# Pre-norm decoder layer, 64 sequence pairs on one core: half-array self mask behind the scores, float32 cross projections, merged high parts, FFN normalisation on GpSimd, new instruction lists

## The edit

- The self mask follows the self scores instead of preceding them. Its 64-row operands stand twice, on partitions 0 to 63 and 64 to 127, and the matmul for each of the two score banks uses one of the halves.
- The cross projections take float32 operands: the normalised input and the context are turned as float32, and two float32 matmuls replace six float16 ones. GpSimd's splits of these two inputs go away, and so does the split weight.
- ScalarE writes the high parts of queries and keys with one instruction instead of three, and GpSimd the low parts with one instead of two; the slots have a new layout for it and two buffers.
- The FFN's normalisation moves from VectorE to GpSimd. The moments and the inverse deviations have two buffers.
- The maxima are turned by an ordinary matmul into float32; the softmax sums go to the second score bank and have a semaphore of their own, so the reciprocal no longer waits for the mix.
- The lists of TensorE, ScalarE, VectorE and GpSimd are reordered; part of it only moves the point where a step begins. The set-up is reordered: the memory of the cross attention is cleared at the start, and the first moments come before the rest of the set-up.

```diff
+BLOCK = HEADS * SLOT + SLOT
+HIGH_STEP, LOW_STEP = BLOCK + DH, BLOCK - 2 * DH
...
-LAST_LAG = 7
+LAST_LAG = 8
...
-        "c_bfloat": packed(BF16, np.eye(128), future, np.tile(np.eye(SEQ), (1, 8)), shift_pick.reshape(SHIFT_ROWS, HPAIRS * 128)),
+        "c_bfloat": packed(BF16, np.eye(128), np.tile(future, (2, 2)), np.tile(np.eye(SEQ), (2, 8))),
+        "c_pick": packed(BF16, pick.reshape(SHIFT_ROWS, HPAIRS * TOK)),
...
-        moments = sb("moments", [128, 3, 2])
+        moments = sb("moments", [128, 2, 3, 2])
         var_eps = sb("var_eps", [128, 3])
-        rstd = sb("rstd", [128, 3])
+        rstd = sb("rstd", [128, 2, 3])
...
-            s.inputsT = sb(f"{n}_inputsT", [128, 2, 2, TOK], F16)
-            s.slots = sb(f"{n}_slots", [128, 2, HEADS, SLOT], F16)
+            s.inputsT = sb(f"{n}_inputsT", [128, 2, TOK], F16 if s.causal else F32)
+            s.slots = sb(f"{n}_slots", [128, 2, 2 * HIGH_STEP], F16)
...
+        def slot_block(s, u, a):
+            return s.slots[:, u, a * BLOCK:a * BLOCK + HEADS * SLOT]
+
...
+        def high_slots(s, u):
+            return slot_view(s, u, 0, HIGH_STEP)
+
+        def low_slots(s, u):
+            return slot_view(s, u, 2 * DH, LOW_STEP)
+
...
+            clear_cross()
+
...
             def split_low(p):
                 pool.wait_ge(A.high_ready, index(p, 1))
-                pool.tensor_tensor(A.slots[:, 0, :, 16:24], rot[:, 0], A.slots[:, 0, :, 0:8], ALU.subtract)
-                pool.tensor_tensor(A.slots[:, 1, :, 8:16], rot[:, 1], A.slots[:, 1, :, 0:8], ALU.subtract).then_inc(A.low_ready, 1)
+                pool.tensor_tensor(low_slots(A, p.u)[:, :, :, 0:DH], rot[:], high_slots(A, p.u)[:, :, :, 0:DH], ALU.subtract).then_inc(A.low_ready, 1)
...
             @for_live_pairs
+            def normalize_ffn(p):
+
+                t = later(p, LAG_FFN)
+                pool.wait_ge(rstd_ready, index(t, 1))
+                pool.tensor_scalar(normed[2][:], x_of(p), moments[:, t.u, 2, 0:1], rstd[:, t.u, 2:3], ALU.subtract, ALU.mult).then_inc(normed_ready[2], 1)
...
             @for_live_pairs
-            def split_cross(p):
-                pool.wait_ge(normed_ready[1], index(p, 1))
-                split_input(1, normed[1][:], B.inputs_turned, p)
-
...
-            @for_live_pairs
-            def split_context(p):
-                pool.wait_ge(context_loaded[p.u], half_count(p, 16))
-                split_input(3, context[:, p.u, :], B.inputs_turned, p)
...
             def step(at):
 
-                split_context(at(3))
                 add_rotation(at(1))
                 inverse_deviation(at(0))
                 split_low(at(1))
-                split_cross(at(3))
+                normalize_ffn(at(6))
+                split_ffn(at(6))
                 split_self(at(0))
+                add_out_bias(at(4))
                 hidden_low(at(7))
                 cross_low(at(3))
-                split_ffn(at(6))
-                add_out_bias(at(4))
-
-            run(step, {1: clear_cross, LAG_CROSS: lambda: pool.wait_ge(out_bias_ready, 1)})
+
+            run(step, {4: lambda: pool.wait_ge(out_bias_ready, 1)})
...
-            def high_parts(s, q, k):
-
-
-                act.activation(s.slots[:, 0, :, 0:16].rearrange("p h (r d) -> p h r d", d=DH),
-                               q.unsqueeze(2).broadcast_to([128, HEADS, 2, DH]), ACT.Copy)
-                act.activation(s.slots[:, 1, :, 0:8], k, ACT.Copy)
-                act.activation(s.slots[:, 1, :, 16:24], k, ACT.Copy).then_inc(s.high_ready, 1)
+            def high_parts(s, qk, p):
+
+                if p.first >= 2:
+                    act.wait_ge(s.slots_turned, index(p, -1))
+                act.activation(high_slots(s, p.u)[:, :, :, 0:2 * DH].rearrange("p a h (r d) -> p a h r d", d=DH),
+                               qk[:].unsqueeze(3).broadcast_to([128, 2, HEADS, 2, DH]), ACT.Copy).then_inc(s.high_ready, 1)
 
...
             def step(at):
 
-                turn_ffn_in(at(7))
-                exponent(B, at(5))
-                self_high(at(1))
-                self_values(at(1))
-                ffn_tanh(at(7))
-                take_shift(A, at(2))
-                take_stacked(A, at(1))
-                turn_cross_in(at(3))
                 exponent(A, at(2))
                 hidden_high(at(7))
+                turn_self_in(at(0))
                 cross_high(at(3))
                 cross_values(at(3))
-                turn_self_in(at(0))
                 take_shift(B, at(4))
                 take_stacked(B, at(3))
-
-            run(step, {LAG_CROSS: lambda: act.wait_ge(cross_cleared, 1)})
+                turn_ffn_in(at(6))
+                exponent(B, at(4))
+                self_high(at(0))
+                self_values(at(0))
+                take_shift(A, at(1))
+                ffn_tanh(at(6))
+                turn_cross_in(at(2))
+                take_stacked(A, at(0))
+
+            run(step, {3: lambda: act.wait_ge(cross_cleared, 1)})
...
+            all_moments(pair_at(0))
...
             def step(at):
 
-                all_moments(at(0))
+                all_moments_after_first(at(0))
                 maximum(A, at(2))
-                normalize(1, LAG_CROSS, at(3))
                 split_max(A, at(2))
-                ffn_gated(at(7))
-                normalize(0, 0, at(0))
+                normalize_cross(at(3))
                 invert(B, at(5))
                 scale_mixed(B, at(5))
+                ffn_gated(at(7))
+                normalize_self(at(0))
+                add_residual(B, at(5))
                 ffn_hidden(at(7))
-                add_residual(B, at(5))
-                normalize(2, LAG_FFN, at(6))
                 add_qk_bias(at(3))
                 maximum(B, at(4))
                 split_max(B, at(4))
...
                 rotate(at(0))
                 add_residual(A, at(2))
 
-            run(step, {1: late_setup, LAG_CROSS: add_up_out_bias})
+            run(step, {1: spread_value_bias, 2: add_up_out_bias, 3: late_setup})
...
             @for_live_pairs
             def turn_cross(p):
+                pe.wait_ge(normed_ready[1], index(p, 1))
+                pe.wait_ge(context_loaded[p.u], half_count(p, 16))
+                if p.first >= 1:
+                    pe.wait_ge(B.stacked_ready, index(p))
+                pe.transpose(B.lin[:, 0:TOK], normed[1][:], ident[:])
+                pe.transpose(B.lin[:, TOK:2 * TOK], context[:, p.u, :], ident[:]).then_inc(B.inputs_turned, 1)
+
...
             @for_live_pairs
             def cross_qkv(p):
                 pe.wait_ge(B.inputsT_ready, index(p, 1))
-                for part_in, part_w in ((0, 0), (0, 1), (1, 0)):
-                    mm(B.lin[:, 0:D], B.inputsT[:, 0, part_in], w_cross16[:, part_w, 0:D], part_in + part_w == 0)
-                    last = mm(B.lin[:, D:3 * D], B.inputsT[:, 1, part_in], w_cross16[:, part_w, D:3 * D], False)
-                last.then_inc(B.qkv_ready, 1)
+                mm(B.lin[:, 0:D], B.inputsT[:, 0], w_cross[:, 0:D], True)
+                mm(B.lin[:, D:3 * D], B.inputsT[:, 1], w_cross[:, D:3 * D], False).then_inc(B.qkv_ready, 1)
 
...
-            @for_live_pairs
-            def mask_scores(p):
-
-                if p.first >= 1:
-                    pe.wait_ge(A.x_updated, index(p))
-                for n in range(2):
-                    mm(A.scores[:, n, :], future, key_is, True)
+            def token_block(g, b):
+                return slice(g * TOK + b * SEQ, g * TOK + (b + 1) * SEQ)
 
             @for_live_pairs
             def scores(s, p):
 
                 pe.wait_ge(s.diag_ready[p.u], half_count(p, 64))
-                if not s.causal:
-                    if p.first >= 1:
-                        pe.wait_ge(s.x_updated, index(p))
+                if p.first >= 1:
+                    pe.wait_ge(s.x_updated, index(p))
                 for g in range(GROUPS):
                     for b in range(2):
-                        cols = slice(g * TOK + b * SEQ, g * TOK + (b + 1) * SEQ)
                         last = mm(s.scores[SEQ * b:SEQ * (b + 1), g // 2, 256 * (g % 2):256 * (g % 2 + 1)],
-                                  s.stacked[:, p.u, 0, cols], s.key_diag[:, p.u, 2 * g + b].rearrange("p h k -> p (h k)"), not s.causal and g % 2 == 0)
-                last.then_inc(s.scores_ready, 1)
-
-            def scoresT_bank(s, p, n):
-                for m in range(4):
-                    hp = 4 * n + m
-                    for b in range(2):
-                        cols = slice(hp // 2 * TOK + b * SEQ, hp // 2 * TOK + (b + 1) * SEQ)
-                        mm(s.scores[:, n, m * TOK + b * SEQ:m * TOK + (b + 1) * SEQ],
-                           s.key_diag[:, p.u, hp // 2 * 2 + b, 2 * (hp % 2):2 * (hp % 2) + 2].rearrange("p h k -> p (h k)"), s.stacked[:, p.u, 0, cols],
-                           m == 0 and b == 0)
+                                  s.stacked[:, p.u, 0, token_block(g, b)], s.key_diag[:, p.u, 2 * g + b].rearrange("p h k -> p (h k)"), g % 2 == 0)
```

(84 more changed lines are left out.)

242 lines of the change are left out of this document (119 added, 123 removed).

## What the kernel has to compute

```python
x = x + attn(layernorm(x), Wqkv, Wo, log_xi, pi_gate, e_gate)     # rotary, decay bias, causal
x = x + xattn(layernorm(x), ctx, ctx, W_q, b_q, W_k, b_k, W_v, b_v, W_o, b_o)
x = x + ffn(layernorm(x), w_gate, w_up, w_down)                    # silu(gate) * up, hidden 384

# attn:  scores = rot(q) @ rot(k).T / sqrt(8) - |i - j| / xi * gate; causal mask; softmax; @ v; @ Wo.T
# xattn: scores = (q @ W_q.T + b_q) @ (k @ W_k.T + b_k).T / sqrt(8); softmax; @ v; @ W_o.T + b_o
```

## Where the time went without the edit

| | us |
|---|---|
| median of 3 runs (789.84 to 790.97) | 790.11 |
| the profiled execution | 790.01 |
| its span in the profile | 788.2 |
| TensorE (PE) busy | 705.2 (89%) |
| VectorE (DVE) busy | 638.7 (81%) |
| ScalarE (ACT) busy | 620.3 (79%) |
| GpSimd (POOL) busy | 524.5 (67%) |

### Its profile

How to read it: one execution, slowest core, us unless ns; L and a number is a source line. 1 busy time by engine, 2 the same in 40 slices (tenths; PEclk the granted TensorE clock), 3 DMA queues, 4 the chain that set the end, 5 groups by cost and what they waited for, 6 DMA issues and landing times.

```text
span 788.2 us, 35203 instructions
## 1 busy us (share of the span) xinstructions
PE 705.2 (89%) x14018; PEld 549.0 (70%) x14018; DVE 638.7 (81%) x1721; ACT 620.3 (79%) x1606; POOL 524.5 (67%) x1116
## 2 busy tenths in 40 slices
PE   0468999999999999999999999999999999999963
PEld 0246777777777777777777777777777777777752
DVE  3446888888888888888888888888888888888752
ACT  1347888888888888888888888888888888888741
POOL 5435677767766676767776776767776777677533
PEclk9989999999999999999999999999999999999985
DMA  5223122222222221222222121222222122212110
GB/s 168 57 66 82 33 37 37 40 41 38 35 38 43 38 35 37 42 40 36 36 40 43 37 36 37 43 38 35 38 42 41 36 37 39 44 35 38 33 22 11
DMA packets 167444, 33.52 MB, mean 43 GB/s; under 512 B 142064, under 2 KB 166768, under 8 KB 167280
## 3 DMA queue, kind: packets, MB, share of 16 engines
q1 hardware_dynamic: 166416, 29.73, 20.0%
q10 hardware_dynamic: 864, 1.53, 0.5%
HBM read 10.25 MB, written 4.19 MB: 18 GB/s over the span
## 4 chain that ended last, share of the span: by engine, by line
ACT 37%; issue 20%; PE 20%; DVE 12%; POOL 8%; DMA 1%; SPq 0%; DVEq 0%; ACTq 0%; POOLq 0%
PE psum L777 12%; ACT cross_stacked L538 7%; ACT cross_values L476 6%; PE psum L834 5%; ACT self_values L476 4%; ACT ffn_tanh L521 4%; POOL self_split L374 3%; ACT self_inputsT L447 3%; POOL self_split L372 3%; DVE cross_qk L694 3%; ACT self_slots L462 3%; PE psum L784 3%; DVE self_normed L667 3%; DVE ffn_normed L667 2%; ACT cross_slots L464 2%
## 5 line engine op out<-in xcount | busy, mean ns | idle before, releaser
L411 POOL TENSOR_TENSOR ffn_hidden<-ffn_hidden 128x384 f16<-128x384 f32 x64 | 58.8, 918 | 121.4 <-ACT ffn_hidden L529 121.4
L538 ACT ACTIVATE cross_stacked<-psum 128x1024 f16<-128x1024 f16 x64 | 65.5, 1023 | 55.9 <-PE psum L834 55.9
L701 DVE TENSOR_REDUCE self_neg_max<-psum 128x16 f32<-128x1024 f32 x64 | 78.4, 1225 | 33.0 <-PE psum L777 32.8
L701 DVE TENSOR_REDUCE cross_neg_max<-psum 128x16 f32<-128x1024 f32 x64 | 78.4, 1225 | 12.3 <-PE psum L777 11.8
L538 ACT ACTIVATE self_stacked<-psum 128x1024 f16<-128x1024 f16 x64 | 65.5, 1023 | 23.3 <-PE psum L834 23.3
L512 ACT ACTIVATE self_probs<-psum 128x1024 f32<-128x1024 f32 x64 | 66.0, 1031 | 1.3 <-PE psum L777 1.2
L512 ACT ACTIVATE cross_probs<-psum 128x1024 f32<-128x1024 f32 x64 | 65.5, 1023 | 2.0 <-PE psum L777 1.7
L713 DVE RECIPROCAL self_inv_sum<-psum 128x128 f32<-128x128 f32 x64 | 60.5, 945 | 7.4 <-PE psum L777 7.4
L348 POOL TENSOR_TENSOR rstd<-var_eps,minus_half 128x3 f32<-128x3 f32 x71 | 61.1, 860 | 5.5
L713 DVE RECIPROCAL cross_inv_sum<-psum 128x128 f32<-128x128 f32 x64 | 60.9, 952 | 0.4 <-PE psum L777 0.3
L730 DVE SCALAR_TENSOR_TENSOR ffn_gated<-ffn_tanh,psum 128x384 f32<-128x384 f32 x64 | 35.5, 554 | 26.9 <-ACT ffn_tanh L521 26.8
(11 more groups left out here) (141 smaller groups left out, 2220.7 us busy)
## 6 DMA issues: line engine op xcount, KB each, us to landing
self_key_diag<-self_stacked SPq DMA_DIRECT2D x256, 32.0 KB, 2.0
cross_key_diag<-cross_stacked SPq DMA_DIRECT2D x256, 32.0 KB, 2.0
context<-in_ctx SPq DMA_DIRECT2D x64, 64.0 KB, 2.2
out_x<-x_all SPq DMA_DIRECT2D x64, 64.0 KB, 1.8
x_all<-in_x SPq DMA_DIRECT2D x3, 896.0 KB, 6.4
x_all<-in_x SPq DMA_DIRECT2D x1, 832.0 KB, 12.2
w_int<-in_w_int ACTq DMA_DIRECT2D x1, 576.0 KB, 7.8
c_bfloat<-in_c_bfloat ACTq DMA_DIRECT2D x1, 448.0 KB, 5.7
```

The source lines that it names most:

```text
L411: pool.tensor_tensor(F.hidden16[:, 1], F.hidden[:], F.hidden16[:, 0], ALU.subtract).then_inc(F.hidden_low, 1)
L538: act.activation(s.stacked[:, p.u].rearrange("p a n -> p (a n)"), s.lin.bitcast(F16), ACT.Copy).then_inc(s.stacked_ready, 1)
L701: dve.tensor_reduce(s.neg_max[:], s.scores.rearrange("p b (h k) -> p (b h) k", k=SEQ), AX.X, ALU.max, negate=True).then_inc(s.max_ready, 1)
```

## On the chip

Change in run time: -3.7%.

The changed kernel takes 760.6 us (759.9 to 761.9, 4 runs) against 790.0 us: a ratio of 0.9633, 95% interval 0.9611 to 0.9655. The span of the profiled execution is 758.1 us against 788.2 us.

What follows compares the result with a forecast made beforehand. No engine alone sets the end; the chain of waits runs most on ScalarE (37%), so work off ScalarE and VectorE counts, TensorE about even. 64 x 0.6 = 38 us plus about 3 us of set-up gives 749 us, 8 in 10 between 720 and 785.

Steps and rivals of the forecast that it cites:

- the distance between a maximum and its turn: In TensorE's list: a longer distance between a maximum and its turn takes out some of TensorE's waits; no size given.
- ScalarE's copies: On ScalarE, three copies of high parts become one, twice a step: 0.2 us saved per attention.
- The other 0.2 us of the forecast: On ScalarE, the copy of the cross inputs halves from 512 to 256 columns: 0.59 us to about 0.38.
- VectorE loses 0.34 us: VectorE gives up the FFN normalisation, 0.34 us.
- GpSimd has the room: GpSimd, busy 142.1 of 200 us, can take the FFN normalisation, as it drops four splits.
- the mask: On TensorE, the mask costs 0.60 us a step; its two halves of the array should overlap: minus 0.3.
- float32 on TensorE: Two float32 products and two float32 transposes replace six and four float16 ones, adding 0.3 to 0.4 us in all.
- 3 us from the set-up: Before the steady loop: a shorter set-up saves about 3 us.
- The strongest other side: TensorE is the real limit, mask halves don't overlap, float32 adds unhidden 0.35 us a step: 812 us; slower had chance 0.13.

## Afterwards

### Why the prediction had the direction and nearly the size, and where its steps were wrong

The prediction said 749 us, between 720 and 785 us; the kernel takes 760.6 us instead of 790.0 us. It forecast a step shorter by 0.6 us, and 0.51 us was measured (11.12 us to 10.61 us). That the size came so near is luck. The 0.6 us was added up from work taken off ScalarE, as the old chain of waits ran most on it. ScalarE did get lighter by as much, from 9.59 to 8.85 us busy a step, but the step is shorter because waits of TensorE went away, to which the prediction gave no size, and a collision that it did not foresee took 16 us back.

**The main cause.** The gain is that of two parts together, neither of which gains alone. The new order puts more of TensorE's work between the cross scores and the turn of their maxima, and has the cross input turned earlier, 0.38 us after the turn of the self maxima instead of 0.90 us (402.34 and 401.96 us after, 406.68 and 405.78 us before). The float32 projections take away GpSimd's split of that input, so that it is ready when TensorE comes to it. With float16 projections put back and all else of the change kept, TensorE's weight loads wait 14.1 us in 18 steps (0.78 us each) for the split, and the kernel takes 791.0 us. With float32 as the only change to the old order it takes 798.9 us. With both, TensorE is idle for 1.3 of 200 us instead of 6.5 us, and the waits of its weight loads for other engines and for transfers that the profile lists fall from 1.0 to 0.45 us a step. The old order with float32 and the merged copy together was not run, and no run separates the order from the doubled buffers, the merged low parts and the moved softmax sums that came with it.

**Right: the distance between a maximum and its turn.** The prediction said that the longer way would take out waits of TensorE. The wait for the split of the cross maxima (VectorE's instruction that makes two bfloat16 parts of them), 7.2 us in 18 steps before, 0.4 us a step, is gone. The sum of the prediction had no term for it.

**Wrong: ScalarE's copies, 0.4 us a step of the forecast gain.** The step took the chain of the old order and applied it to the new one. In the old order the merged copy of the high parts does gain: alone it makes 776.6 us, 12 us, half of the 0.4 us in 64 steps. In the new order it loses: with three copies put back the changed kernel takes 746.5 us, 14 us less. ScalarE finishes earlier, GpSimd starts its low parts of the cross queries and keys 0.07 us ahead of VectorE's split of the cross maxima, and the split takes 0.64 us instead of 0.18, ending when GpSimd's instruction ends. VectorE's list is in order, so its FFN residual and its scaling of the self attention's mix come later, and TensorE waits for the one at the turn of the FFN input and for the other at the projection behind it. With a single wait added, so that GpSimd starts behind the split, the kernel takes 744.5 us. These two places of TensorE's list are 0.24 us a step shorter there, and the whole step 0.25 us. This one collision costs 16 us, more than the 11.6 us by which the forecast was too low. Without it the single copy is worth about 2 us (744.5 us against the 746.5 us with three copies), not 0.4 us a step. The other 0.2 us of the forecast, the shorter copy of the cross inputs, came as a duration (592 to 384 ns); no run prices it apart.

The split has both its inputs in SBUF. The Trainium skill, page "SBUF — State Buffer", section "Who interferes with whom", says that such an instruction of VectorE contends with a GpSimd instruction that reads SBUF, and that the order in which the two are issued decides which of them is blocked. The trace agrees: GpSimd's instruction starts first, at 406.64 us, and ends at 407.31 us, and the split ends at 407.35 us.

The collision also hides what float32 is worth. The run with float16 projections is free of it (its split of the cross maxima takes 179 ns), so the kernel to set beside its 791.0 us is the one with the added wait, 744.5 us: 46 us, or 0.68 us a step (11.04 and 10.36 us). That is near the wait of 0.78 us for GpSimd's split less the 0.13 us by which float32 lengthens TensorE's list.

**Wrong: VectorE loses 0.34 us.** It lost the normalisation and got back more in held instructions. Its busy time is 175.0 of 200 us at 11.12 us a step before, 9.73 us a step, and 186.8 of 200 us at 10.61 us after, 9.91 us: the split of the cross maxima went from 335 to 639 ns and that of the self maxima from 167 to 453 ns. The second is still held in the kernel with the added wait (459 ns), and TensorE waits 3.6 us for it in 18 steps there; no run held GpSimd back at that place. GpSimd needs 839 ns for the normalisation that took VectorE 337 ns. With it back on VectorE, and GpSimd's split of the FFN input at the end of its list, the kernel takes 749.5 us, and the split of the cross maxima 228 ns on average; most of that gain is the collision again. "GpSimd has the room" was true of its busy share (71% before), and was not the question: when it runs is what costs.

**Mis-sized: the mask.** Its group fell from 0.60 to 0.39 us a step, 0.2 instead of 0.3, and with the full width put back the kernel takes 762.6 us, so it is worth 2 to 3 us. A likely reason, not tested by itself, is that an earlier maximum meets GpSimd for longer: the split of the self maxima is 453 ns with the half-width mask and 330 ns with the full width.

**Mis-sized: float32 on TensorE.** The prediction put 0.3 to 0.4 us a step on the float32 products and transposes. By the starts of the matmuls they lengthen TensorE's list by 0.13 us: the products of the cross projections take 0.75 us of it instead of 0.64, the transposes 0.25 instead of 0.23.

**Wrong: 3 us from the set-up.** The first maximum comes 1.4 us later. The clearing of the cross attention's memory was moved to where VectorE prepares the angles, and one instruction there takes 4.51 us and ends when GpSimd is done. No run moved the clearing back.

**The strongest other side** was that the halves of the mask don't overlap and that TensorE's float32 work adds to its list and nothing hides it, with 812 us. The mask's halves do overlap (0.60 to 0.39 us). In the old order float32 makes the kernel slower, by 9 us; in the new order the stalls that it removes are larger.

### What to carry to other kernels

Read a chain of waits as a property of the order that it was taken in: when lists are reordered, work off the old chain's engine may be worth nothing, or less. An order and a shorter path can each lose alone and gain together, so try both before dropping either. When work moves to GpSimd or starts earlier there, look up which VectorE instruction it will now run beside, above all a short one that TensorE is waiting for; here one semaphore wait that held GpSimd back took the changed kernel from 760.6 to 744.5 us.

### What the runs showed of the hardware

A VectorE instruction of 16 columns with both inputs in SBUF took 0.18 us when it started ahead of GpSimd's and 0.64 us when GpSimd had begun 0.07 us earlier; one of 64 columns took 4.51 us beside GpSimd's memsets, where the same instruction took 0.20 us in the kernel before. Which of the two engines comes first by some hundredths of a microsecond, over and over in nearly every step, decided 14 to 16 us of 760 us.

By the starts of TensorE's matmuls, six float16 products of the cross projections took 0.64 us and the two float32 products that replace them 0.75 us. The mask's two matmuls of 512 columns on 64 rows took 0.60 us a step one after the other and 0.39 us on the two halves of the array.

One ScalarE copy of 512 columns took 622 ns; with three copies put back, those of 256, 128 and 128 columns took about 0.83 us from the first start to the last end (403.66 to 404.49 us), so merging them is worth about 0.2 us on the engine itself.
